# Second cross attention: four batches of a round in one call instead of two calls of two batches

### What is the reference?

```python
    def _L1_xattn_ref(x, latents, mask, ln_x_w, ln_x_b, ln_l_w, ln_l_b, Wq, Wkv, q_scale, k_scale, Wo, ln_o_w, ln_o_b):
        import jax, jax.numpy as jnp
        import numpy as np
        DIM, DIM_HEAD, HEADS, SCALE = (128, 64, 8, 8.0)
        INNER = DIM_HEAD * HEADS
        LN_EPS = 1e-05
        L2_EPS = 1e-12

        def layer_norm(x, w, b):
            mu = jnp.mean(x, axis=-1, keepdims=True)
            var = jnp.mean(jnp.square(x - mu), axis=-1, keepdims=True)
            return (x - mu) * jax.lax.rsqrt(var + LN_EPS) * w + b

        def l2norm(t):
            n = jnp.sqrt(jnp.sum(jnp.square(t), axis=-1, keepdims=True))
            return t / jnp.maximum(n, L2_EPS)
        b, n, _ = x.shape
        m = latents.shape[1]
        x = layer_norm(x, ln_x_w, ln_x_b)
        latents = layer_norm(latents, ln_l_w, ln_l_b)
        q = latents @ Wq
        kv_input = jnp.concatenate([x, latents], axis=1)
        kv = kv_input @ Wkv
        k, v = jnp.split(kv, 2, axis=-1)

        def to_heads(t):
            return t.reshape(t.shape[0], t.shape[1], HEADS, DIM_HEAD).transpose(0, 2, 1, 3)
        q, k, v = map(to_heads, (q, k, v))
        q = l2norm(q) * q_scale
        k = l2norm(k) * k_scale
        sim = jnp.einsum('bhid,bhjd->bhij', q, k) * SCALE
        full_mask = jnp.concatenate([mask, jnp.ones((b, m), dtype=bool)], axis=1)[:, None, None, :]
        max_neg = -jnp.finfo(sim.dtype).max
        sim = jnp.where(full_mask, sim, max_neg)
        attn = jax.nn.softmax(sim.astype(jnp.float32), axis=-1).astype(sim.dtype)
        out = jnp.einsum('bhij,bhjd->bhid', attn, v)
        out = out.transpose(0, 2, 1, 3).reshape(b, m, INNER)
        return layer_norm(out @ Wo, ln_o_w, ln_o_b)

# in the body, after the first layer:
x = x + _L1_xattn_ref(ctx_1024, _layernorm(x, axis=-1), mask_BxS2_bk0, L1_xattn_ln_x_w, L1_xattn_ln_x_b, L1_xattn_ln_l_w, L1_xattn_ln_l_b, L1_xattn_Wq, L1_xattn_Wkv, L1_xattn_q_scale, L1_xattn_k_scale, L1_xattn_Wo, L1_xattn_ln_o_w, L1_xattn_ln_o_b)
```

### What does the change do?

One call of `cross1` takes all four batches of a round. It makes the keys of batch 0 alone, then runs 16 units; the key tiles of batches 1, 2 and 3 stand beside the units of batches 0, 1 and 2, and the units of batch 3 have none beside them. The row statistics of batches 2 and 3 stand beside units as well, where before those of a call's second batch stood beside its first batch's tiles and those of its first batch ahead of them. The normalised rows of three batches are kept in turn (`b % 3`), keys of two (`b % 2`), and there is one mask, remade ahead of each batch's first unit. The latents of both pairs are normalised and projected to queries at the start. The ending, output projection and normalisation, is run once, for both pairs. Buffers that no longer fit have moved; their offsets are left out below, with renamings and changed counts of waits.

```diff
@@ cross1 and what calls it @@
 R1_KT1, R1_SQ, R1_PAIR = 0, 4 * WIDE, 4 * WIDE + 1024
-R2_ROWS, R2_KN, R2_Q, R2_QSQ = 0, 2 * NK * P, 2 * NK * P + 1536, 2 * NK * P + 2048
-assert R1_PAIR + 3 * P <= AWAY and R2_QSQ + 512 <= AWAY
+R2_ROWS, R2_KN, R2_QB, R2_LATT = 0, 3 * NK * P, 3 * NK * P + 1536, 3 * NK * P + 1536 + 1024
+assert R1_PAIR + 3 * P <= AWAY and R2_LATT + 2 * P <= AWAY
+NB = 4
...
-
-B_STEPS = [[16, 17, 18, 19], [20, 21, 22, 23], [24, 25, 26], [27, 28, 29]]
-
-
-def cross1(nc, M, k, batch_seen, weights, load_rows):
+def key_steps(s):
+
+    b, i = s // 4, s % 4
+    return [NK * (b + 1) + 2 + n for n in (range(0, 4), range(4, 8), range(8, 11), range(11, 14))[i]] if b < NB - 1 else []
...
         def _(sp):
-            for b in range(2):
-                sp.dma_start(seen[b], batch_seen(b).broadcast_to((P, S))).then_inc(seen_in[b].sem, 16)
-            for b in range(2):
+            for b in range(NB):
+                if b >= 1:
+                    sp.wait_ge(masked.sem, masked.at(b))
+                sp.dma_start(seen, batch_seen(b).broadcast_to((P, S))).then_inc(seen_in.sem, 16)
                 sp.wait_ge(xhat.sem, xhat.at(NT * (b + 1)))
                 load_rows(sp, b)
-            if k == 1:
-                sp.wait_ge(scores.sem, scores.at(8))
-                load_away(sp, M, 0, weights)
-                sp.wait_ge(weighed.sem, weighed.at(8))
-                load_away(sp, M, 1, weights)
+            sp.wait_ge(scores.sem, scores.at(4 * NB))
+            load_away(sp, M, 0, weights)
+            sp.wait_ge(weighed.sem, weighed.at(4 * NB))
+            load_away(sp, M, 1, weights)
...
             def score(u):
...
                 if u % 4 == 0:
                     pe.wait_ge(moved.sem, moved.at(at_turn[("k", NK * (b + 1) - 1)] + 1))
                 if u >= 1:
                     pe.wait_ge(used.sem, used.at(u))
...
-                pe.matmul(M.psD[:, P:P + WIDE - MAIN], qb[:, b, u % 4, :], kT[b][:, u % 4, MAIN:], start=True, stop=True)
+                pe.matmul(M.psD[:, P:P + WIDE - MAIN], qb[b][:, u % 4, :], kT[b % 2][:, u % 4, MAIN:], start=True, stop=True)
                 for a in range(0, MAIN, 512):
-                    mm = pe.matmul(M.psS[:, a:a + 512], qb[:, b, u % 4, :], kT[b][:, u % 4, a:a + 512], start=True,
+                    mm = pe.matmul(M.psS[:, a:a + 512], qb[b][:, u % 4, :], kT[b % 2][:, u % 4, a:a + 512], start=True,
                                    stop=True)
...
+            for k in BOTH:
+                pe.wait_ge(normed.sem, normed.at(k + 1))
+                mm = pe.transpose(M.psD[:, k * P:(k + 1) * P], lat[k], M.w("ident"))
+            mm.then_inc(lat_turned.sem, 1)
...
-            for s in range(10):
-                steps = B_STEPS[s] if s < 4 else []
-                if s < 8:
+            for s in range(4 * NB + 2):
+                steps = key_steps(s)
+                if s < 4 * NB:
                     score(s)
...
-                if n < 2 * NK and j < NK - 1:
+                if n < NB * NK and j < NK - 1:
                     if j == 0:
                         act.wait_ge(cshift.sem, cshift.at(b + 1))
-                    act.activation(rows[:, b, j, :], M.ctxN[b][:, j, :], ACT.Identity, bias=shifts[b][:, j:j + 1],
+                        if b >= 3:
+                            act.wait_ge(weighed.sem, weighed.at(4 * (b - 2)))
+                    act.activation(rows[:, b % 3, j, :], M.ctxN[b % 2][:, j, :], ACT.Identity, bias=shifts[b][:, j:j + 1],
                                    scale=devs[b][:, j:j + 1]).then_inc(xhat.sem, 1)
...
                 a = KV_TILES[j][0]
                 g = at_turn[("k", n)]
                 act.wait_ge(turned.sem, turned.at(g + 1))
+                if b >= 2 and j == 0:
+                    act.wait_ge(scores.sem, scores.at(4 * (b - 1)))
                 src = turns[g % 2][:, :].rearrange("p (c s) -> p c s", s=P)[:, :, 0:m]
-                act.activation(kT[b][:, :, a:a + m], src, ACT.Copy).then_inc(moved.sem, 1)
+                act.activation(kT[b % 2][:, :, a:a + m], src, ACT.Copy).then_inc(moved.sem, 1)
...
-            for n in range(2 * NK):
+            for n in range(NB * NK):
                 inverse_norm(n)
-                if n == 2:
-                    pool.wait_ge(norm2.sem, norm2.at(1))
-                    pool.tensor_tensor(small[:, 8:16], small[:, 0:8], half[:, 0:8], ALU.pow).then_inc(rnorm.sem, 1)
-                if n == 9:
-                    inverse_deviation(1)
-                if NK + 2 <= n < NK + 6:
-                    scale_rows(0, n - NK - 2)
+                if n in (2, 4):
+                    k = (n - 2) // 2
+                    pool.wait_ge(norm2.sem, norm2.at(k + 1))
+                    pool.tensor_tensor(q_rnorm(k), q_norm2(k), half[:, 0:8], ALU.pow).then_inc(rnorm.sem, 1)
+                b, i = n // NK, n % NK
+                if i == 9 and b + 1 < NB:
+                    inverse_deviation(b + 1)
+                if b >= 1 and 2 <= i < 6:
+                    scale_rows(b - 1, i - 2)
             for c in range(4):
-                scale_rows(1, c)
+                scale_rows(NB - 1, c)
...
             def row_stats(b, js):
-                if k == 1 and js[0] == 0:
-                    dve.wait_ge(M.rows[b].sem, rows_in[b])
+                if b >= 2 and js[0] == 0:
+                    dve.wait_ge(M.rows[b - 2].sem, rows_in[b - 2] + 32)
                 for j in js:
-                    ins = dve.bn_stats(bn[:, 6 * j:6 * j + 6], M.ctxN[b][:, j, :])
+                    ins = dve.bn_stats(bn[:, 6 * j:6 * j + 6], M.ctxN[b % 2][:, j, :])
...
             def make_mask(b):
-                dve.wait_ge(seen_in[b].sem, seen_in[b].at(16))
-                dve.tensor_scalar(mask[b][:, 0:S], seen[b], -GONE, GONE, ALU.mult, ALU.add)
-                dve.memset(mask[b][:, S:WIDE], 0.0).then_inc(masked.sem, 1)
+                dve.wait_ge(seen_in.sem, seen_in.at(16 * (b + 1)))
+                if b == 0:
+                    dve.memset(mask[:, S:WIDE], 0.0)
+                dve.tensor_scalar(mask[:, 0:S], seen, -GONE, GONE, ALU.mult, ALU.add).then_inc(masked.sem, 1)
...
+            def latent_rows(b):
+
+                if b >= 3:
+                    dve.wait_ge(weighed.sem, weighed.at(4 * (b - 2)))
+                dve.tensor_copy(rows[0:T, b % 3, NK - 1, :],
+                                lat[b // 2][(b % 2) * T:(b % 2 + 1) * T, :]).then_inc(lat_rows.sem, 1)
...
+            def beside_keys(n):
+
+                b, i = n // NK + 1, n % NK
+                if b < NB:
+                    if 2 <= i <= 8:
+                        row_stats(b, range(2 * (i - 2), min(2 * (i - 1), NT)))
+                    if i == 8:
+                        row_sums(b)
+                    if i == 10:
+                        row_shift(b)
...
-            link(dve.bn_stats(M.stat[:, 0:6], M.XN(k)))
-            link(dve.bn_aggr(M.stat[:, 6:8], M.stat[:, 0:6]))
-            dve.tensor_scalar(M.stat[:, 8:9], M.stat[:, 7:8], EPS, None, ALU.add).then_inc(var.sem, 1)
+            for k in BOTH:
+                dve.tensor_scalar(M.XN(k), M.X(k), M.stat[:, 12 + 2 * k:13 + 2 * k], M.stat[:, 18 + k:19 + k], ALU.subtract,
+                                  ALU.mult).then_inc(norm.normed.sem, 1)
...
             row_shift(0)
-            link(dve.memset(qb, 0.0))
-            dve.wait_ge(normed.sem, normed.at(1))
-            for b in range(2):
-                dve.tensor_copy(rows[0:T, b, NK - 1, :], lat[b * T:(b + 1) * T, :]).then_inc(lat_rows.sem, 1)
+            for k in BOTH:
+                link(dve.tensor_scalar(lat[k], M.XN(k), M.stat[:, 12 + 2 * k:13 + 2 * k], M.stat[:, 18 + k:19 + k],
+                                       ALU.subtract, ALU.mult))
+                link(dve.tensor_tensor(lat[k], lat[k], M.w("x1_lat_w"), ALU.mult))
+                dve.tensor_tensor(lat[k], lat[k], M.w("x1_lat_b"), ALU.add).then_inc(normed.sem, 1)
+            for a in both_qb:
+                ins = dve.memset(a, 0.0)
+            link(ins)
+            dve.wait_ge(normed.sem, normed.at(2))
+            for b in range(3):
+                latent_rows(b)
             for n in range(NK + 2):
                 key_step(n)
                 if n == 1:
...
-                    row_stats(1, range(2 * (n - 2), min(2 * (n - 1), NT)))
+                    measure_queries(0)
+                if n == 3:
+                    measure_queries(1)
+                beside_keys(n)
...
+                    scale_queries(0)
+                if n == 6:
...
-                                ins.then_inc(formed.sem, 1)
+                    form_queries(0)
                 if n == 12:
-                    make_mask(0)
-            for s in range(10):
-                steps = B_STEPS[s] if s < 4 else []
-                if 1 <= s <= 8:
+                    form_queries(1)
+            for s in range(4 * NB + 2):
+                steps = key_steps(s)
+                if 1 <= s <= 4 * NB:
                     share(s - 1)
```

(116 more changed lines are left out.)

165 lines of the change are left out of this document (89 added, 76 removed).

### What does the profiler show before the change?

The page is one execution under the profiler, slowest core; times in us unless marked ns, Lnnn a source line. Parts: engine busy times, 40 slices in busy tenths (PEclk is TensorE's granted clock), DMA queues, the critical chain, the costliest instruction groups (busy, mean ns, idle before and its releaser), DMA issues. The chain is left out here.

```text
span 4666.2 us, 67864 instructions
## 1 busy us (share of the span) xinstructions
PE 3586.1 (77%) x25068; PEld 2540.1 (54%) x25068; DVE 2757.8 (59%) x6781; ACT 2154.6 (46%) x4170; POOL 1093.2 (23%) x705
## 2 busy tenths in 40 slices
PE   4776777899577678789857776789977767688996
PEld 3444545677345445577634544567754454366774
DVE  3885552466787654346678665435667855543665
ACT  2764442333485544233457454324436745432442
POOL 1544340000253433000035253200004524410000
PEclk9998998899698899789979898879988989897997
DMA  6540002010353001100145200200005510020001
GB/s 203 70 80 11 11 19 96 4 33 30 44 65 67 18 11 48 61 11 25 30 64 69 47 15 11 108 1 18 18 30 74 70 35 15 11 108 1 18 18 31
DMA packets 108133, 198.80 MB, mean 43 GB/s; under 512 B 9442, under 2 KB 84108, under 8 KB 105868
## 3 DMA queue, kind: packets, MB, share of 16 engines
q1 hardware_dynamic: 107788, 194.25, 18.6%
HBM read 141.23 MB, written 0.52 MB: 30 GB/s over the span
## 5 line engine op out<-in xcount | busy, mean ns | idle before, releaser
L211 POOL TENSOR_TENSOR stat<-stat,weights 128x2 f32<-128x2 f32 (+1 forms) x60 | 38.6, 643 | 2318.7 <-DVE stat L201 2186.9
L733 DVE TENSOR_SCALAR_CACHE_REDUCE arena<-scores_banks 128x1024 f32<-128x1024 f32 (+1 forms) x512 | 486.4, 987 | 40.5 <-PE scores_banks L544 39.8
L701 POOL TENSOR_TENSOR arena<-arena 128x1601 f32<-128x1601 f32 x120 | 431.8, 3598 | 322.1 <-DVE arena L746 322.1
L644 ACT ACTIVATE arena<-arena,small 128x1601 f32<-128x1601 f32 x256 | 418.9, 1636 | 135.7 <-DVE small L736 132.3
L1787 POOL TENSOR_TENSOR row_numbers<-row_numbers,weights 128x8 f32<-128x8 f32 (+1 forms) x224 | 368.1, 1645 | 387.1 <-DVE row_numbers L1832 384.5
L272 PE MATMUL scores_banks<-ctx_cols,arena 128*128 128x512 f32 (+3 forms) x1088 | 417.0, 535 | 37.7 <-PEq L2090 21.8
L298 PE MATMUL bank_d<-arena,ctx_rows 128*128 128x128 f32 (+3 forms) x3536 | 423.0, 277 | 4.3 <-DVE arena L2180 4.3
L298 PEld LDWEIGHTS bank_d<-arena,ctx_rows 128*128 128x128 f32 (+1 forms) x3536 | 405.3, 192 | 5.8 <-DVE arena L2180 5.8
L544 PE MATMUL scores_banks<-arena,weights 128*128 128x512 bf16 (+1 forms) x1024 | 262.6, 348 | 108.0 <-DVE arena L733 72.3
L272 PEld LDWEIGHTS scores_banks<-ctx_cols,arena 128*128 128x128 f32 (+1 forms) x1088 | 198.3, 194 | 255.9 <-issue 237.4
L1831 DVE TENSOR_REDUCE row_numbers<-weights 128x8 f32<-128x512 f32 (+1 forms) x224 | 152.7, 682 | 222.7 <-ACT weights L1714 209.6
(11 more groups left out here) (425 smaller groups left out, 7862.0 us busy)
## 6 DMA issues: line engine op xcount, KB each, us to landing
arena<-weights SPq DMA_DIRECT2D x256, 150.1 KB, 4.5
weights<-in_weights SPq DMA_DIRECT2D x8, 4096.0 KB, 12.9
ctx_cols<-in_ctxT SPq DMA_DIRECT2D x34, 800.5 KB, 7.4
ctx_rows<-in_ctx SPq DMA_DIRECT2D x34, 768.0 KB
arena<-weights SPq DMA_DIRECT2D x128, 100.1 KB, 4.6
arena<-in_experts SPq DMA_DIRECT2D x4, 3072.0 KB, 10.1
weights<-in_weights SPq DMA_DIRECT2D x1, 11791.0 KB, 43.0
arena<-in_ctxT SPq DMA_DIRECT2D x8, 800.5 KB
```

The costliest lines, as they stand in the source:

```text
L644: act.activation(buf(u, s), buf(u, s), ACT.Exp, bias=negmax_col(u, s), accum_out=first_total(u) if s == 0 else second_total(u)).then_inc(p ...
L701: pool.tensor_tensor(buf(u, 0), buf(u, 0), buf(u, 1), ALU.add).then_inc(weights.sem, 1)
L733: dve.tensor_scalar(buf(u, s)[:, a:e], M.psS[:, a:e], 1.0, None, ALU.mult, ALU.max, accum_out=max_col(u, s, p)).then_inc(used.sem, 1)
```

### How fast was the old version?

| what | value |
|---|---|
| median of 3 runs | 4670.45 us (4664.6 to 4676.9) |
| the profiled execution's own time | 4667.6 us |
| its span | 4666.2 us |
| TensorE busy | 3586.1 us (77%) |
| VectorE busy | 2757.8 us (59%) |
| ScalarE busy | 2154.6 us (46%) |
| GpSimd busy | 1093.2 us (23%) |
| mean granted TensorE clock | 0.894 of full speed |

### What was expected?

Tiles alone were taken as bound by the chain through all engines, units alone by TensorE, units with tiles nearly so. 69 + 3 x 64 + 27 + 24 = 312 us against 336 saves 96 us in four rounds: 4574 us, range 4515 to 4640.

### Did it help?

The edit saved 4.0% of the run time.

The changed kernel takes 4482.4 us (median; 4477.5 to 4482.9) against 4670.4 us: a ratio of 0.9595, with a 95% interval of 0.9578 to 0.9611.

A forecast was written before the change was run, and what follows sets the result against it.

The forecast's parts named there:

- A lead and an ending go: Attention, each round: the change removes one lead of 61 us and one ending of 23 us, 84 us.
- the two calls: Attention before the change: two calls of a round follow each other at about 168 us, 336 us a round.
- The lead and the ending that stay: Single call: lead 69 us, with about 8 us of latent and query work added for the second pair; ending 24 us.
- The three units between the sets and the ending: Single call, after the three sets: a term of 27 us in the round's 312 us.
- A full set of units with tiles costs 64 us: Four units beside tiles: 57 us before, about 64 us when full, row statistics included; counted three times a round.
- TensorE is at its limit, so there tiles aren't free.: Units with tiles: TensorE is nearly at its limit, busy 28.08 of 30 us, so tiles there cost time.
- The rival: Full sets: TensorE's work and tile chain don't overlap, about 72 us each, 336 us stay, 4690 us; no separate chance given.

### Why the direction was right and the size wrong

**The main cause.** The changed kernel makes the keys of three batches of a round beside the attention's units (two heads' scores, softmax and weighing each) and those of one alone; before, it was two and two. When the keys of one of the three were made alone again, in the same single call, the kernel took 4609.8 us in place of 4482.4, and the attention 331.0 us a round in place of 304.4. So 26.6 of the 41.5 us that a round of the attention gained are this overlap. The other 15 us are the net gain of the single call: a lead (latents and first keys, made alone) and an ending fewer, against a longer lead, ending and first set of units. They are the difference between 346 us in two calls and 331.0 us in one call with the same number of overlapped batches. A further 20 us of the 188 were gained in layers with unchanged code.

**A lead and an ending go.** The prediction put 61 and 23 us on them and 168 us on a call. The lead of the second call took 63.6 us and the ending of the first 23.1, and the two calls 340.5 us where 336 were used. The step was right, and short by 4.5 us a round, 18 us in all.

**The lead and the ending that stay.** They were forecast at 69 and 24 us, and took 69.5 and 26.2 us. The three units between the sets and the ending were forecast at 27 us and took 27.0.

**A full set of units with tiles costs 64 us: this step failed.** A set is four units with 14 key tiles beside them. The prediction took the 57 us of the old set, where the first two units have no weighing beside them and the last two tiles are empty, and added about 7 us for weighing, two more tiles and row statistics. It forecast 192 us for three sets; they took 60.2, 59.7 and 56.4 us, 176.3 us in all, 15.7 us less a round and 63 us in all. Two things were wrong with the term.

First, it was used three times, and only the middle set has all the added work. The first still has no weighing beside its first two units; the last has no statistics of a further batch, and its last two tiles are empty as before. The last set alone is short by 7.6 of the 15.7 us.

Second, the middle set, which has all of it, grew over the old one by 2.5 us and not by 7. The weighing was added where TensorE had waits. The first two steps of the old set, and then of the middle set after the change (window, length, busy us of TensorE, of its weight loads, of VectorE, ScalarE and GpSimd, granted clock, DMA share and rate):

```profile
442.30:459.00 16.70, 9.81 (x38) 5.07 (x37) 10.14 (x20) 10.53 (x20) 13.09 (x11) 1.00 0.00 0
459.00:476.00 17.00, 13.38 (x55) 7.66 (x53) 10.14 (x24) 11.10 (x23) 7.25 (x7) 0.90 0.18 50
```

```profile
512.70:530.00 17.30, 15.60 (x84) 10.08 (x82) 11.98 (x29) 11.76 (x25) 13.64 (x11) 1.00 0.04 13
530.00:545.10 15.10, 13.85 (x74) 9.16 (x74) 11.47 (x40) 10.10 (x22) 7.35 (x7) 1.00 0.19 54
```

TensorE got 46 and 19 matmuls more there, the weighing and, in the first step, also the turning of the weights of the unit before. Yet the steps changed only from 16.7 to 17.3 and from 17.0 to 15.1 us. The wait that took the work up was one for VectorE's scaling of the keys, in the old steps:

```profile
L1598 PE MATMUL bank_a<-weights 128*128 128x512 f32 x8 | 5.4, 768 | 7.7 <-DVE weights L1839 7.7
```

For the other bank it waited 1.6 us there. After the change these waits were 0.2 and 0.3 us in the same two steps. Part of the second step's fall is the clock, 0.90 before and 1.00 after: 3.4 us at half speed, at most 1.7 us. The last step, with the two tiles that had been empty, is the one that grew, from 10.9 to 13.8 us. Runs agree that the added work mostly fell into waits. With 13 of 14 weighing products left out of these units the middle set fell only from 59.7 to 58.3 us, though TensorE was busy 9 us less; a clock that was lower for 6.8 us explains at most 3.4 us of what didn't come. With 11 of 13 row statistics of a batch left out it fell only to 59.3 us. With 22.4 us of GpSimd's work added to the tiles' chain it grew only to 63.6 us.

**"TensorE is at its limit, so there tiles aren't free."** The prediction read this from a window of 30 us in which TensorE was busy 28.08 us. That window leaves out most of the two steps above, where it was busy 9.81 of 16.7 and 13.38 of 17.0 us; over the whole old set it was 45.07 of 57.2. In the middle set after the change it was 55.3 of 59.7 us, and even there it didn't set the time alone: in the two last steps, at a granted clock of 1.00 in both kernels, leaving weighing out took 3.1 and 3.0 us from TensorE and 0.9 and 1.3 us from the time. Tiles are made in a loop of 3.3 us each: VectorE scales the keys of a tile and so frees a bank, TensorE projects the next tile into it, ScalarE squares, VectorE sums and then scales again. In one such turn TensorE's projection waited 0.36 us for the scaling and VectorE's sum 1.85 us for the square. The Trainium skill, Perfetto Trace Analysis, section Identifying the Most-Contended Engine, says that the busy share of TensorE's matmuls is not a good measure of how near it is to its roofline, because pipelined instructions look smaller in a trace. No run here measures that distance; what they show is that at 93% busy TensorE did not set the time alone.

**What sets 59.7 us is only partly settled.** With a second sum of VectorE in each turn of that loop, some 8.4 us a set of 14 tiles by its start times, the three sets grew by 5.7, 4.1 and 2.8 us, the first of them also at a lower clock. So about half of what is added to the loop appears, 0.17 to 0.24 of what is added to GpSimd's part, and 0.3 to 0.4 of what is taken from TensorE. No single engine or loop explains the set. No run added work to TensorE, and how much is due to the loop and how much to the units' own work on VectorE between its turns wasn't separated.

**The rival.** The strongest rival was that units and tiles hardly overlap, 72 us a set and no gain. Units alone take 9.0 us each, 36 us for four, so 14 tiles beside them cost 59.7 - 36 = 23.7 us. Alone, in the run with one overlap undone, 14 tiles took 85.5 - 36 = 49.5 us. The rival is out.

**What the prediction didn't have.** The second self attention, whose code is unchanged, fell from 34.6 to 29.8 us in the first round, as its granted clock rose from 0.60 to 0.73; over four rounds it gave 18 us, and the unchanged cross attention ahead of it 5 us. When all that follows the attention was made to start 8 us later the same code took 31.6 us at 0.63, and with the statistics left out it took 33.6 us at 0.60. So this gain isn't a merit of the change but a matter of when and after what the following layers run; for the forecast it was luck. Without it the kernel would have taken some 4502 us, still below the forecast range of 4515 to 4640 us. The Trainium skill, TensorE: Matmul & The Clock Gate, section What's actually happening, says of the window in which the chip looks at TensorE's activity that "it doesn't reset when your kernel starts", so that the point at which the clock changes depends on where in it the work falls. By that rule the same layer at another time gets another clock, and the traces agree: 29.8 to 34.6 us for the same instructions, and 31.5, 29.9 and 33.7 us in three rounds of one execution, of the kernel with GpSimd's work added. No run separates the time at which the layer starts from what TensorE did just ahead of it.

**The sum.** 96 us forecast, plus 63 (sets), plus 18 (the two calls before), minus 11 (ending 2.2 and lead 0.5 us longer than forecast, four times), plus 20 (other layers) gives 186 us, and the spans of the two profiled executions differ by 185.1 us. The first round stands for all four in this sum.

### What carries over to other kernels?

Before you add up the cost of work that moves beside other work, look at the waits in the very steps where it will stand, and not in the busiest window: here the added weighing went to steps in which TensorE was busy 9.81 of 16.7 and 13.38 of 17.0 us. Count for each repeated part which of the added work it really gets. A busy share of 93% doesn't say that the engine alone sets the pace; price it by taking some work away or adding some in one run, and compare steps with the same granted clock. When a kernel has phases of little TensorE activity, hold a forecast of a change against layers it doesn't touch as well: here they moved the total by about 20 us, 0.4%, 18 us of it in one layer whose granted clock rose, so changes of that size are read from the time of the stage and not from the total.

### What did the hardware show that was not expected?

One layer of unchanged instructions took 29.8, 31.6, 33.6 or 34.6 us at a granted clock of 0.73 to 0.60. In the changed kernel the time was the same in all four rounds, but with some 20 us of GpSimd's work added to each set the first three rounds took 31.5, 29.9 and 33.7 us. With 13 of 14 weighing products taken from TensorE its granted clock in the middle set was 0.94 in place of 1.00, and in the three units behind the sets, whose work is unchanged, 0.83 in place of 1.00, so that they took 30.2 us in place of 27.0.
